# A graph layer on one core: the softmax operations of a batch spread over more VectorE places, its transposes moved, the sums one step later

## The chip, the core and the metric

One core of one Trainium2 chip runs the whole kernel. The metric is the device time of one execution in microseconds; lower is better. A comparison of two versions of this kernel tells apart differences of about 1%.

## What is computed

The reference, cut to what matters, for 100,000 nodes of 128 features and 50,000 edges that are sorted by their target `dst`:

```
z_node = x @ Wn.T                      # 100000 x 128
z_edge = edge_attr @ We.T              # 50000 x 128, from 64 features
logits = z_node[src] @ a_src + z_node[dst] @ a_dst + z_edge @ a_e
e      = leaky_relu(logits, 0.2)
alpha  = softmax of e over the edges that share a dst
h      = segment_sum(alpha[:, None] * z_node[src], dst)
out    = layernorm(x + h)              # over the 128 features
```

## The kernel before

The nodes are cut into 782 tiles of 128; six tiles make a unit, so there are 131 units (0 to 130; the last has two tiles). For each unit four windows of up to 128 edges are handled, since edges are sorted by target and each group of three tiles has at most two windows.

A prologue (to about 100 us) scores the edges, finds where each window starts and fills index tables. After it the kernel is one software pipeline, written out by hand: five engines run the same loop over steps `t` (155 of them, `STEPS`), and each does in step `t` its share for different units. Nothing is planned at run time; each engine's queue runs strictly in its order and semaphores hold it where data isn't there.

- GpSimd (POOL), `gather` (L373): four indirect DMAs per unit bring the source rows of its four windows into `src_rows`, a ring of 4 units. A gather waits only until TensorE has read the unit four back.
- TensorE (PE), `fast_tensor`: in step `t` it transposes the gathered rows of unit `t` (`pe_src`, L759), projects those of unit `t - 1` (`pe_project`, L774), multiplies match matrices for a sub-batch of six units when one is complete (`pe_b`, L839), and aggregates a unit that is some 15 units back (`pe_agg`, L954 and L959, 20 matmuls).
- ScalarE (ACT), `fast_scalar`: copies out of PSUM (`act_src` L766, `act_zs` L782, `act_y` L966), the Exp of the softmax (`act_exp`, L925), a Ln and an Exp per block for the layernorm (`act_root`, L1017 and L1019), and the normalisation (`act_norm`, L1028).
- VectorE (DVE), `fast_vector`: in step `t` six rounds `k` of a dot product per tile of unit `t` (`dve_dot`, L792), matches (`dve_match`, L823), statistics of the unit that was aggregated in step `t - 1` (`dve_stats`, L973) and selection matrices for the unit that is aggregated in step `t + 1` (`dve_select`, L942).
- SyncE (SP), `fast_sync`: loads of x (`load_x`, L367), of the relative indices (`load_rel`, L687), of the softmax rows, and the stores (`store`, L704).

The softmax is computed for a batch of 12 units at a time (the first batch has 7 units, the last 4): 48 windows lie in 48 rows of 128 edges. `rows_from` names the step T0 after the last unit of a batch (T0 = 7, 19, 31, ... 127, and 131). The text calls this step T0, the next T0+1 and so on. `dve_rows` has 13 parts: 0 `b_edge`, 1 `ab_cols`, 2 `pen`, 3 `zt`, 4 `z`, 5 `m_run`, 6 `m_seg`, 7 `z_sub`, then (after ScalarE's Exp) 8 `s_run`, 9 `s_seg`, then (after TensorE's transposes) 10 `sum_cols`, 11 `inv_cols`, 12 `w_cols`. Each part waits for the one before it. Where a part stands among VectorE's other work is set by `ROWS_AT`: a step has 24 places (4 in each round `k`: after the dot, after the match, after the statistics, after the selection), place 20 is in round 5 of step T0, place 24 is the first of T0+1, place 48 the first of T0+2, place 72 the first of T0+3. In `RSTD_AT` stand the places of the layernorm chain of a block of six units (`dve_rstd`, L984 to L1011); its first three parts precede ScalarE's `act_root`, the fourth (`square`, L997) waits for it.

TensorE takes part in the softmax at two points: `pe_ab_rows` (L920) turns `ab_cols` into rows in step T0+1, behind `pe_src`; `pe_softmax_cols` (L931, L933) turns `ex` and `s_seg` into columns, at the end of step T0+1, behind both aggregations of that step; its first transpose waits for `ex_ready`, its second for `sums_ready`. ScalarE's `act_exp` stands in step T0+1 between the normalisation of tiles 2 and 3 and the first copy of `act_y`.

`AGG` gives the step in which a unit is aggregated, `NORM` the one in which it is normalised. From the second batch on these are unit + 15 and unit + 23. Rings: `zs_ring` 16 units, `x_ring` 29 units; SyncE stores a unit one step after its `NORM` step and loads unit `t + 3` in step `t` into the slot of unit `t - 26`.

Of the kernel before, what the change touches and what calls it, by code (L numbers as in the profile page):

```python
# [39 lines left out]
def gnn_layer(nc, x, src, dst, edge, Wn, We, Wa, out):  # L40
# [22 lines left out]
    def windows(u):  # L63
        return 2 if u == TAIL else UW

    def tiles(u):
        return TAIL_TILES if u == TAIL else UT

    def groups(u):
        return 1 if u == TAIL else UG  # L70
# [18 lines left out]
    AGG = {}  # L89
    for k, batch in enumerate(batches):  # L90
        for u in batch:
            AGG[u] = max(AGG.get(u - 1, -1) + 1, batch[-1] + 4)
    blocks = [range(a, min(a + RB, NU)) for a in range(0, NU, RB)]
    block_of = {u: j for j, block in enumerate(blocks) for u in block}
    NORM = {}
# [6 lines left out]
    rows_from = {batch[-1] + 1: k for k, batch in enumerate(batches)}  # L102
# [10 lines left out]
    with ctx:  # L113
# [230 lines left out]
        def at_least(eng, sem, value):  # L344

            if value > 0:
                eng.wait_ge(sem, value)
# [328 lines left out]
        def v_norms(u):  # L676
            return 2 if NORM[u] >= NU and u != TAIL else 0
# [77 lines left out]
        def pe_src(pe, u):  # L755
            pe.wait_ge(src_in[u % GR], 16 * UW * (u // GR) + 16 * windows(u))
            at_least(pe, src_sb, u - 1)
            for w in range(windows(u)):
                last = nc.tensor.transpose(t_bank[u % 2][:, w * P:(w + 1) * P], src_rows[:, u % GR, w, :], ident[:, :])  # L759
            last.then_inc(src_ps, 1)  # L760
# [7 lines left out]
        def pe_project(pe, u, i):  # L768
            if i == 0:
                pe.wait_ge(src_sb, u + 1)  # L770
            at_least(pe, zs_sb, UG * (u - 1) + i + 1)
            for j in range(2):
                w = 2 * i + j
                last = nc.tensor.matmul(z_bank[i][:, j * (D + 1):(j + 1) * (D + 1)], src_t[:, u % 2, w * P:(w + 1) * P],  # L774
                                        wn_v[:, :], start=True, stop=True)
            last.then_inc(zs_ps, 1)
# [51 lines left out]
        def pe_b(pe, u):  # L828
            k = batch_of[u]
            s = sub_of[u]  # L830
            pe.wait_ge(b_split, 4 * (s + 1))
            pe.wait_ge(match_ready, u + 1)
            at_least(pe, w_ready, k)
            for w in range(windows(u)):
                i, j = divmod(w, 2)
                at = 3 * (UW * (u - batches[k][0]) + w)
                here = [m for m in (j, j + 1) if GT * i + m < tiles(u)]
                for m in here:
                    last = nc.tensor.matmul(row_bank[:, at:at + 3], match[:, u % MR, m - j, w * P:(w + 1) * P],  # L839
                                            b_three[:, s % 2, b_slot(u, GT * i + m), :],  # L840
                                            start=(m == here[0]), stop=(m == here[-1]))
            last.then_inc(b_ps, 1)
# [74 lines left out]
        def pe_ab_rows(pe, k):  # L917
            n = sum(windows(u) for u in batches[k])
            pe.wait_ge(ab_ready, k + 1)
            nc.tensor.transpose(row_bank[0:n, ROWS_COLS:ROWS_COLS + P], ab_cols[:, 0:n], ident[:, :]).then_inc(ab_row, 1)  # L920
# [6 lines left out]
        def pe_softmax_cols(pe, k):  # L927
            n = sum(windows(u) for u in batches[k])
            pe.wait_ge(ex_ready, k + 1)
            at_least(pe, w_ready, k)  # L930
            nc.tensor.transpose(row_bank[:, EX_COLS:EX_COLS + n], ex[0:n, :], ident[0:n, 0:n])  # L931
            pe.wait_ge(sums_ready, k + 1)
            nc.tensor.transpose(row_bank[:, SUM_COLS:SUM_COLS + n], s_seg[0:n, :], ident[0:n, 0:n]).then_inc(softmax_cols, 1)  # L933
# [13 lines left out]
        def pe_agg(pe, u, i):  # L947
            n = UG * u + i
            bank = y_bank[n % 3]
            last_tile = group_tiles(u) - 1  # L950
            at_least(pe, y_sb, n - 2)
            if i == 0:
                pe.wait_ge(select_ready, u + 1)
            nc.tensor.matmul(bank[:, 0:group_tiles(u) * D], ident[:, :],  # L954
                             x_tiles(u, GT * i, group_tiles(u)).rearrange("p k d -> p (k d)"), start=True, stop=False)
            for m, j in ((0, 0), (1, 0), (1, 1), (2, 1)):
                if m > last_tile:
                    continue
                last = nc.tensor.matmul(bank[:, m * D:(m + 1) * D], select[:, u % 2, 2 * i + j, (m - j) * P:(m - j + 1) * P],  # L959
                                        zs_ring[:, u % ZR, 2 * i + j, 0:D], start=False, stop=(m == last_tile and j == 1))  # L960
            last.then_inc(y_ps, 1)
# [7 lines left out]
        def dve_stats(v, u, k):  # L969
            j = block_of[u]  # L970
            if k % GT == 0:
                v.wait_ge(y_sb, UG * u + k // GT + 1)
            ins = nc.vector.bn_stats(bn6[:, j % 2, UT * (u - blocks[j][0]) + k, :], x_tiles(u, k).rearrange("p k d -> p (k d)"))  # L973
            if k == tiles(u) - 1:
                ins.then_inc(stats_done, 1)
# [68 lines left out]
        def fast_tensor(pe):  # L1044
            for t in range(STEPS):
                u = agg_at.get(t)
                if t < NU:
                    pe_src(pe, t)
                if t - 1 in rows_from:
                    pe_ab_rows(pe, rows_from[t - 1])  # L1050
                if 0 <= t - 1 < NU:
                    for i in range(groups(t - 1)):
                        pe_project(pe, t - 1, i)
                if 0 <= t - 1 < NU and t - 1 == subs[sub_of[t - 1]][-1]:
                    for b in subs[sub_of[t - 1]]:
                        pe_b(pe, b)
                if u is not None:
                    for i in range(groups(u)):
                        pe_agg(pe, u, i)
                if t - 1 in rows_from:  # L1060
                    pe_softmax_cols(pe, rows_from[t - 1])

        def fast_scalar(act):
            for t in range(STEPS):
# [20 lines left out]
                    act_y(act, u, 1)  # L1085

        PLACES = 4 * UT
        ROWS_AT = [20, 21, 22, 27, 28, 29, 30, 31, 38, 39, 49, 50, 51]
        RSTD_AT = [1, 2, 3, 12, 13, 14, 15]

        def fast_vector(v):
            def chains(t, at):
                for ago in range(3):
                    if t - ago in rows_from and at + ago * PLACES in ROWS_AT:
                        dve_rows(v, rows_from[t - ago], ROWS_AT.index(at + ago * PLACES))
                if t in rstd_from and at in RSTD_AT:
                    dve_rstd(v, rstd_from[t], RSTD_AT.index(at))

            for t in range(STEPS):
                sel, stat, n = agg_at.get(t + 1), agg_at.get(t - 1), norm_at.get(t)  # L1100
                split = sub_of[t] if t < NU and t == subs[sub_of[t]][-1] else None
                for k in range(UT):
                    if t < NU and k < tiles(t):
                        dve_dot(v, t, k)
                    chains(t, 4 * k)
                    if t < NU and k in (2, 4):
                        dve_match(v, t, k // 2 - 1)
                    chains(t, 4 * k + 1)
                    if stat is not None and k < tiles(stat):
                        dve_stats(v, stat, k)  # L1110
                    chains(t, 4 * k + 2)
                    if n is not None and tiles(n) - v_norms(n) <= k < tiles(n):
                        dve_norm(v, n, k)
                    if sel is not None and 0 <= k - 2 < windows(sel):
                        dve_select(v, sel, k - 2)
                    chains(t, 4 * k + 3)
                if split is not None:
                    for part in range(4):
                        dve_split(v, split, part)
                if t < VC - VP:  # L1120
                    for part in range(2):
                        dve_edges(v, VP + t, part)
                if t == VC - VP - 1:
                    v.wait_ge(edge_v_used, VC)
                    v.wait_ge(edge_rest_in, 16)
                    nc.vector.tensor_tensor_reduce(out=score_junk[0:ER, :], in0=edge_rest[0:ER, :], in1=v_edge[0:ER, :],
                                                   scale=1.0, scalar=0.0, op0=ALU.mult, op1=ALU.add,
                                                   accum_out=score_rest[0:ER, :]).then_inc(score_ready, 1)
# [330 lines left out]
```

## Time and profile before

| | us |
|---|---|
| median of 3 runs | 826.73 |
| the runs | 827.93, 826.73, 820.5 |
| the profiled execution, its own time | 826.83 |
| its span in the profile | 825.1 |
| granted TensorE clock, mean | 0.937 |

The span is the time from the first to the last instruction; the 1.7 us around it belong to the execution's own time. All instants below are microseconds from the span's start. A row of a timeline gives the start, the duration, the engine, the line, the operation with what it writes and reads, a count where equal instructions follow one another, and in square brackets the idle time ahead of it with its releaser.

### The profile page before, as it was taken

To read this page: it belongs to the slowest core of one execution; us is meant where nothing else is said; L and a number is where in the kernel's file an instruction comes from. 1 tells how busy PE (TensorE), PEld (TensorE's weight loads), DVE (VectorE), ACT (ScalarE), POOL (GpSimd) and SP (SyncE) were. 2 spreads that over 40 slices of the span, in tenths; PEclk is the share of its full clock that TensorE was granted. 3 is DMA by queue.
4 is the path that set the end of the run, shared out by engine and by line. 5 is a ranking of instruction groups with operands and counts; after the bars stand their busy time and mean duration, and the time that the engine had idled before them with its cause. 6 is when DMAs were issued, how large, how long until landed. Compare 5 with 4: busy or idle time off the path is not lost.

```text
span 825.1 us, 18757 instructions
## 1 busy us (share of the span) xinstructions
PE 695.4 (84%) x5460; PEld 604.7 (73%) x5460; DVE 723.8 (88%) x3692; ACT 572.9 (69%) x1484; POOL 537.4 (65%) x557
## 2 busy tenths in 40 slices
PE   6963426788988988998999999988998999999892
PEld 5953326677877877887887887877887887887671
DVE  3788434889989999999999999989999999998994
ACT  2222103268468878888888888878888888886678
POOL 3477457777777777777777777777777777760000
PEclk9998555896999999999999999999999999999997
DMA  8887739436567997988987987987997987972336
GB/s 265 272 239 219 197 75 280 121 81 185 150 183 207 253 233 200 257 240 215 250 239 221 251 245 211 253 211 216 250 241 213 250 250 207 257 193 79 95 116 196
DMA packets 246695, 171.54 MB, mean 208 GB/s; under 512 B 16691, under 2 KB 236208, under 8 KB 246560
## 3 DMA queue, kind: packets, MB, share of 16 engines
q1 hardware_dynamic: 228592, 130.66, 56.4%
q0 software_dynamic: 17424, 35.73, 17.7%
q10 hardware_dynamic: 576, 3.93, 1.3%
q8 instruction: 45, 0.74, 0.4%
q14 instruction: 58, 0.48, 0.2%
HBM read 117.88 MB, written 52.79 MB: 207 GB/s over the span
## 4 chain that ended last, share of the span: by engine, by line
POOL 31%; DVE 23%; PE 18%; issue 12%; DMA 9%; SPq 4%; ACT 3%; ACTq 0%; DVEq 0%; POOLq 0%
POOL src_rows L373 29%; PE y_bank L959 7%; PE y_bank L954 6%; DVE select L942 5%; DVE junk L792 4%; DVE bn L973 4%; SPq L367 4%; PE z_bank L774 2%; DVE match L823 2%; DMA rel_bc<-rel_rows 2%; DMA src_rows<-in_x,src_cols 2%; ACT x_ring L1028 2%; PE t_bank L759 2%; DVE x_ring L577 1%; PE row_bank L839 1%
## 5 line engine op out<-in xcount | busy, mean ns | idle before, releaser
L373 POOL DMA_INDIRECT src_rows<-in_x,src_cols x522 | 509.3, 976 | 159.3 <-issue 156.7
L959 PEld LDWEIGHTS y_bank<-zs_ring,select 128*128 128x128 f32 x2086 | 278.8, 194 | 71.1 <-issue 3.9
L1028 ACT ACTIVATE x_ring<-x_ring,shift,rstd 128x128 f32<-128x128 f32 x736 | 317.3, 486 | 0.6 <-DVE shift L1011 0.6
L959 PE MATMUL y_bank<-zs_ring,select 128*128 128x128 f32 x2086 | 279.2, 277 | 0.0
L954 PE MATMUL y_bank<-x_ring,ident 128*128 128x384 f32 x520 | 220.0, 505 | 24.5 <-DVE select L942 24.0
L973 DVE BATCH_NORM_STATS2 bn<-x_ring 128x6 f32<-128x128 f32 x780 | 218.4, 283 | 7.2 <-ACT x_ring L966 6.6
L792 DVE CUSTOM_DVE_ANT_0 junk<-x_ring,v_dst_row 128x128 bf16<-128x128 f32 x780 | 214.9, 279 | 1.6 <-issue 1.1
L942 DVE TENSOR_SCALAR select<-node_iota,rel_cols,w_cols 128x256 f32<-128x256 f32 x522 | 213.6, 409 | 1.3 <-PE y_bank L959 1.2
L966 ACT ACTIVATE x_ring<-y_bank 128x384 f32<-128x384 f32 x260 | 126.5, 487 | 114.3 <-PE y_bank L959 113.1
L774 PE MATMUL z_bank<-wn_v,src_t 128*128 128x129 f32 x1044 | 148.8, 289 | 1.4 <-ACT zs_ring L782 1.4
L774 PEld LDWEIGHTS z_bank<-wn_v,src_t 128*128 128x128 f32 x1044 | 137.1, 205 | 1.8 <-issue 1.6
L766 ACT ACTIVATE src_t<-t_bank 128x512 f32<-128x512 f32 x131 | 77.9, 595 | 80.2 <-PE t_bank L759 80.0
L759 PE MATMUL t_bank<-ident,src_rows 128*128 128x128 f32 x522 | 85.3, 289 | 47.3 <-DMA src_rows<-in_x,src_cols 47.3
L823 DVE TENSOR_SCALAR match<-rel_bc,tile_node 128x512 bf16<-128x512 f16 (+1 forms) x262 | 92.3, 352 | 28.9 <-DMA rel_bc<-rel_rows 28.9
L954 PEld LDWEIGHTS y_bank<-x_ring,ident 128*128 128x128 f32 x520 | 80.4, 195 | 30.6 <-issue 21.4
L759 PEld LDWEIGHTS t_bank<-ident,src_rows 128*128 128x128 f32 x522 | 63.5, 148 | 51.2 <-DMA src_rows<-in_x,src_cols 50.5
L782 ACT ACTIVATE zs_ring<-z_bank 128x258 f32<-128x258 f32 x261 | 87.3, 377 | 7.2 <-PE z_bank L774 6.8
L792 DVE DVE_READ_ACCUMULATOR2_ANT b_node<- 128x1 f32 x782 | 61.0, 78 | 0.2 <-issue 0.2
L839 PE MATMUL row_bank<-b_three,match 128*128 128x3 bf16 x1043 | 29.9, 165 | 17.7 <-DVE b_three L815 17.7
L839 PEld LDWEIGHTS row_bank<-b_three,match 128*128 128x128 bf16 x1043 | 28.5, 97 | 21.2 <-DVE b_three L815 21.0
L501 PEld LDWEIGHTS y_bank<-v_edge,src_t 128*128 128x128 f32 x120 | 27.5, 333 | 0.2 <-ACT src_t L549 0.2
L549 ACT ACTIVATE src_t<-t_bank 128x512 f32<-128x512 f32 (+1 forms) x16 | 9.1, 571 | 24.4 <-PE t_bank L489 24.4
(141 smaller groups left out, 316.0 us busy)
## 6 DMA issues: line engine op xcount, KB each, us to landing
x_ring<-in_x SPq DMA_DIRECT2D x130, 384.0 KB, 5.7
out<-x_ring SPq DMA_DIRECT2D x130, 384.0 KB, 4.6
rel_bc<-rel_rows SPq DMA_DIRECT2D x130, 128.0 KB
x_ring<-in_edge_attr SPq DMA_DIRECT2D x9, 960.0 KB, 5.6
src_rows<-in_x,src_cols POOLq DMA_INDIRECT x522
x_ring<-in_edge_attr ACTq DMA_DIRECT2D x4, 960.0 KB, 6.1
rows_ring<-window_rows SPq DMA_DIRECT2D x10, 48.4 KB
window_rows<-x_ring SPq DMA_DIRECT2D x2, 195.0 KB, 5.5
```

The source lines that it names most:

```text
L373: pool.indirect_dma_start(out=src_rows[:, u % GR, w, :], out_offset=None, in_=x[:, :], in_offset=bass.IndirectOffsetOnAxis(ap=src_cols[:, ...
L759: last = nc.tensor.transpose(t_bank[u % 2][:, w * P:(w + 1) * P], src_rows[:, u % GR, w, :], ident[:, :])
L774: last = nc.tensor.matmul(z_bank[i][:, j * (D + 1):(j + 1) * (D + 1)], src_t[:, u % 2, w * P:(w + 1) * P], wn_v[:, :], start=True, stop=True)
L782: nc.scalar.activation(zs_ring[:, u % ZR, 2 * i:2 * i + 2, :].rearrange("p w d -> p (w d)"), z_bank[i][:, 0:2 * (D + 1)], ACT.Copy).then_i ...
L792: ins = nc.vector.tensor_tensor_reduce(out=junk[:, k, :], in0=x_tiles(u, k).rearrange("p k d -> p (k d)"), in1=v_dst_row[:, :], scale=1.0, ...
L823: ins = nc.vector.tensor_single_scalar(match[:, u % MR, m, 0:n], rel_bc[:, u % RR, 0:n], tile_node[:, m:m + 1], op=ALU.is_equal)
L942: ins = nc.vector.tensor_scalar(select[:, u % 2, w, :], node_iota[:, 1:2 * P + 1], rel_cols[:, g, j:j + 1], w_cols[:, k % 4, at:at + 1], A ...
L954: nc.tensor.matmul(bank[:, 0:group_tiles(u) * D], ident[:, :], x_tiles(u, GT * i, group_tiles(u)).rearrange("p k d -> p (k d)"), start=Tru ...
L959: last = nc.tensor.matmul(bank[:, m * D:(m + 1) * D], select[:, u % 2, 2 * i + j, (m - j) * P:(m - j + 1) * P], zs_ring[:, u % ZR, 2 * i + ...
L966: nc.scalar.activation(x_tiles(u, GT * i, group_tiles(u)).rearrange("p k d -> p (k d)"), y_bank[n % 3][:, 0:group_tiles(u) * D], ACT.Copy) ...
L973: ins = nc.vector.bn_stats(bn6[:, j % 2, UT * (u - blocks[j][0]) + k, :], x_tiles(u, k).rearrange("p k d -> p (k d)"))
L1028: ins = nc.scalar.activation(tile, tile, ACT.Identity, scale=rstd[:, j % 2, at:at + 1], bias=shift[:, j % 2, at:at + 1])
```

## The change

Three things are edited. The units are aggregated one step later (and, since `NORM`, `rstd_from` and `STEPS` are derived from `AGG`, statistics, layernorm chain, normalisation and stores too; there are 156 steps). `pe_softmax_cols` moves from the end of step T0+1 to step T0+2, behind that step's `pe_src` and `pe_project` and ahead of its `pe_b` and `pe_agg`. The 13 parts of `dve_rows` get other places: in T0 stands part 0, in T0+1 parts 1 to 7, in T0+2 parts 8 and 9, in T0+3 parts 10 to 12; before, T0 had parts 0 to 2, T0+1 parts 3 to 9 and T0+2 parts 10 to 12. `act_exp` and `pe_ab_rows` stay where they are.

```
-            AGG[u] = max(AGG.get(u - 1, -1) + 1, batch[-1] + 4)
+            AGG[u] = max(AGG.get(u - 1, -1) + 1, batch[-1] + 5)
...
                     for i in range(groups(t - 1)):
                         pe_project(pe, t - 1, i)
+                if t - 2 in rows_from:
+                    pe_softmax_cols(pe, rows_from[t - 2])
                 if 0 <= t - 1 < NU and t - 1 == subs[sub_of[t - 1]][-1]:
                     for b in subs[sub_of[t - 1]]:
                         pe_b(pe, b)
                 if u is not None:
                     for i in range(groups(u)):
                         pe_agg(pe, u, i)
-                if t - 1 in rows_from:
-                    pe_softmax_cols(pe, rows_from[t - 1])
...
-        ROWS_AT = [20, 21, 22, 27, 28, 29, 30, 31, 38, 39, 49, 50, 51]
+        ROWS_AT = [20, 24, 26, 31, 35, 38, 41, 44, 55, 59, 73, 75, 77]
...
-                for ago in range(3):
+                for ago in range(4):
```

## Rows read from the trace of the kernel before

**Rows 1.** The page's busy times: engine, us, share of the span, instructions.
```profile
PE 695.4 (84%) x5460; PEld 604.7 (73%) x5460; DVE 723.8 (88%) x3692; ACT 572.9 (69%) x1484; POOL 537.4 (65%) x557
```

**Rows 2.** The page's chain that ended last, by engine.
```profile
POOL 31%; DVE 23%; PE 18%; issue 12%; DMA 9%; SPq 4%; ACT 3%; ACTq 0%; DVEq 0%; POOLq 0%
```

**Rows 3.** Waits over the span: waiter, awaited, us in total, times, longest.
```profile
POOL src_rows L373 <- issue: 156.7, 514, 0.3
...
POOL src_rows L373 <- PE t_bank L759: 2.6, 8, 0.4
```

**Rows 4.** Timeline of POOL: the last gather of unit 31 and of unit 127.
```profile
236.47 0.94 POOL L373 DMA_INDIRECT src_rows<-in_x,src_cols  x1 [0.30 <-issue]
...
725.79 0.95 POOL L373 DMA_INDIRECT src_rows<-in_x,src_cols  x1 [0.30 <-issue]
```

**Rows 5.** Timeline of DVE, steps T0 = 103 to T0+1, and step 115's start.
```profile
611.56 0.29 DVE L792 CUSTOM_DVE_ANT_0 junk<-x_ring,v_dst_row 128x128 bf16<-128x128 f32 x1
...
615.30 0.30 DVE L851 TENSOR_REDUCE b_edge<-row_bank 128x48 f32<-128x144 f32 x1
615.64 0.31 DVE L864 TENSOR_TENSOR ab_cols<-b_edge,zs_ring 128x20 f32<-128x20 f32 x2
...
618.62 0.28 DVE L894 TENSOR_TENSOR z_sub<-z,m_seg 48x128 f32<-48x128 f32 x1
...
621.08 0.41 DVE L901 TENSOR_TENSOR_SCAN s_seg<-rows_ring,s_run 48x128 f32<-48x128 f32 x1
621.41 0.26 DVE L792 CUSTOM_DVE_ANT_0 junk<-x_ring,v_dst_row 128x128 bf16<-128x128 f32 x1
...
672.07 0.31 DVE L792 CUSTOM_DVE_ANT_0 junk<-x_ring,v_dst_row 128x128 bf16<-128x128 f32 x1
```

**Rows 6.** Timeline of ACT in step T0+1 = 104.
```profile
619.30 0.31 ACT L925 ACTIVATE ex<-z_sub 48x128 f32<-48x128 f32 x1
619.50 0.48 ACT L966 ACTIVATE x_ring<-y_bank 128x384 f32<-128x384 f32 x1
```

**Rows 7.** Timeline of PE in step T0+1 = 104.
```profile
616.54 0.27 PE L920 MATMUL row_bank<-ident,ab_cols 128*48 128x128 f32 x1
...
620.71 0.26 PE L931 MATMUL row_bank<-ident,ex 48*128 48x48 f32 x1
621.54 0.26 PE L933 MATMUL row_bank<-ident,s_seg 48*128 48x48 f32 x1 [0.57 <-DVE s_seg L901]
```

**Rows 8.** Timelines of DVE and PE in step 112, with a layernorm chain.
```profile
656.46 0.28 DVE L792 CUSTOM_DVE_ANT_0 junk<-x_ring,v_dst_row 128x128 bf16<-128x128 f32 x1
...
659.83 0.20 DVE L997 TENSOR_TENSOR square<-root 128x36 f32<-128x36 f32 x1 [0.43 <-ACT root L1019]
```
```profile
656.87 0.60 PE L759 MATMUL t_bank<-ident,src_rows 128*128 128x128 f32 x4
...
658.20 0.81 PE L954 MATMUL y_bank<-x_ring,ident 128*128 128x384 f32 x2
```

**Rows 9.** Busy times by window: PE, PEld, DVE, ACT, POOL; PEclk, DMA share, GB/s.
```profile
755.75:759.15 3.40, 3.40 (x14) 2.79 (x13) 2.20 (x12) 0.49 (x1) 0.00 (x0) 0.50 0.21 67
302.00:305.40 3.40, 1.94 (x18) 1.75 (x17) 3.30 (x20) 1.62 (x4) 2.49 (x4) 1.00 0.89 229
```

**Rows 10.** Timeline of PE in the tail: first aggregation matmuls of steps.
```profile
754.22 0.83 PE L839 MATMUL row_bank<-b_three,match 128*128 128x3 bf16 x27 [1.45 <-DVE b_three L815]
...
765.24 0.89 PE L954 MATMUL y_bank<-x_ring,ident 128*128 128x384 f32 x2 [1.39 <-DVE select L942]
...
770.04 0.81 PE L954 MATMUL y_bank<-x_ring,ident 128*128 128x384 f32 x2
...
784.09 0.81 PE L954 MATMUL y_bank<-x_ring,ident 128*128 128x384 f32 x2
...
787.16 0.83 PE L954 MATMUL y_bank<-x_ring,ident 128*128 128x384 f32 x2
```

**Rows 11.** The page's DMA issues: KB each, median us from issue to landing.
```profile
out<-x_ring SPq DMA_DIRECT2D x130, 384.0 KB, 4.6
```

More of the change, by code:

```diff
@@ L91, in gnn_layer @@
         for u in batch:
-            AGG[u] = max(AGG.get(u - 1, -1) + 1, batch[-1] + 4)
+            AGG[u] = max(AGG.get(u - 1, -1) + 1, batch[-1] + 5)
     blocks = [range(a, min(a + RB, NU)) for a in range(0, NU, RB)]
@@ L1053, in fast_tensor @@
                         pe_project(pe, t - 1, i)
+                if t - 2 in rows_from:
+                    pe_softmax_cols(pe, rows_from[t - 2])
                 if 0 <= t - 1 < NU and t - 1 == subs[sub_of[t - 1]][-1]:
@@ L1059, in fast_tensor @@
                         pe_agg(pe, u, i)
-                if t - 1 in rows_from:
-                    pe_softmax_cols(pe, rows_from[t - 1])
         def fast_scalar(act):
@@ L1087, in gnn_layer @@
         PLACES = 4 * UT
-        ROWS_AT = [20, 21, 22, 27, 28, 29, 30, 31, 38, 39, 49, 50, 51]
+        ROWS_AT = [20, 24, 26, 31, 35, 38, 41, 44, 55, 59, 73, 75, 77]
         RSTD_AT = [1, 2, 3, 12, 13, 14, 15]
@@ L1092, in chains @@
             def chains(t, at):
-                for ago in range(3):
+                for ago in range(4):
                     if t - ago in rows_from and at + ago * PLACES in ROWS_AT:
```

## Prediction

> **What bounds the kernel now.** I read the page's busy times first. VectorE is busy 88% and TensorE 84% of the span, GpSimd only 65% [rows 1]; the reader might stop at VectorE. The chain that ended last gives GpSimd the largest share, 31%, and VectorE 23% [rows 2]. The waits tell why: between two gathers GpSimd has 0.3 us that it owes to nobody (514 times, 156.7 us), and for TensorE to free the ring of gathered rows it waited 2.6 us in all [rows 3]. So a gather costs 0.95 + 0.30 = 1.25 us, and GpSimd runs at its own pace. From the last gather of unit 31 to that of unit 127 it took 725.79 - 236.47 = 489.3 us for 8 batches, 61.2 us each [rows 4]. Undisturbed, the other engines are a little quicker: VectorE began step 103 at 611.56 and step 115 at 672.07, 60.5 us for one batch [rows 5]. Two floors thus lie 0.7 us apart. A saving on VectorE in the middle of the kernel is worth nothing as long as the gathers come every 61.2; a loss counts only by what it exceeds 0.7 us a batch, but then in every batch. Behind the last gather comes a tail (from about 750 to 825 us) in which nothing hides anything: TensorE aggregates the last 16 units at one per 787.16 - 784.09 = 3.07 us [rows 10], then ScalarE normalises the rest. The sum below is made on the profiled execution, 826.8 us with 825.1 of span; the median of the runs is 826.7, so nothing is added for it.
>
> **VectorE, the spread places.** `ab_cols` waits for `b_edge` right ahead of it: b_edge ends at 615.60 and ab_cols starts at 615.64. Where the next instruction needs nothing of the one ahead it starts early: s_seg ends at 621.49, the dot behind it starts at 621.41 [rows 5]. So a dependent neighbour costs 0.04 + 0.08 = 0.12 us, say 0.11. Before, four of the 13 parts stand so (1 behind 0, 5 behind 4, 7 behind 6, 12 behind 11); after, none. That is 4 x 0.11 = 0.44 us per batch. Bounds: nothing, and 12 x 0.12 = 1.4 if all parts paid.
>
> The Trainium skill says otherwise ("VectorE: DVE Perf Modes", section "The DRAIN you can't avoid"): every VectorE operation is followed by a flush of the pipe, and a semaphore after each costs nothing extra. By it this edit would save 0.0 instead of 0.44 us; the rows above speak against it, and I go by the rows. The sum is not touched, since the gathers hide the saving anyway.
>
> **ScalarE, the Exp.** `act_exp` keeps its place in step T0+1, but what it waits for, `z_sub`, moves from place 31 (round 1) to place 44 (round 5). Queued behind it on ScalarE are both `act_y` copies and two normalisations; the next step's `dve_stats` waits for the first copy. Before, the Exp takes 0.31 and the copy follows, 0.48 [rows 6], so 0.8 us after z_sub the copy is there. VectorE gets from place 44 to the statistics of the next step in about 0.5 (round 5's statistics and selection, then one dot). I put the stall at 0.3 us per batch, between 0 and 0.8. The second copy, about 2.2 us after z_sub, is wanted in round 3 only, some 3 us after.
>
> **TensorE, the transposes.** `pe_ab_rows` is hardly touched: ab_cols comes one place into T0+1, when TensorE has just finished `pe_src` of that step. 0 to 0.3 us late, I take 0. The second transpose is another matter. Before, the first stands 620.71 - 616.54 = 4.17 us behind pe_ab_rows and TensorE then idles 0.57 us for s_seg [rows 7]. After, TensorE has `pe_src` and `pe_project` ahead of it too, 658.20 - 656.87 = 1.33 us [rows 8]; so it is there 5.5 us after pe_ab_rows. s_seg is later by more. Before, it ends 621.49 - 615.95 = 5.5 us after ab_cols, with 18 places between; after, 35 places lie between. Twenty places without a chain took 615.30 - 611.56 = 3.74 us [rows 5], so 17 more are 3.2 us; less the saved waits, that makes 8.3 to 8.8. TensorE waits 8.3 - 5.5 - 0.3 (the first transpose) = 2.5 us, and behind the waiting instruction are queued both aggregations of T0+2, and behind these the next step's `pe_src` and `pe_project`, whose copies by ScalarE precede `act_root`. The wait itself costs little: TensorE is busy 84% of the span and has that time over [rows 1], and the aggregations of T0+2 are wanted only in T0+3. But it carries TensorE's lag to T0+4, where the layernorm chain now stands. In step 112 TensorE began `pe_src` 0.41 us behind VectorE's first dot (656.87 against 656.46) and VectorE idled 0.43 us for the root [rows 8]. After, TensorE begins T0+4 some 0.5 us behind: 0.3 to 1.0 us of stall, I take 0.6. Before, that chain fell in T0+3 with TensorE ahead, and cost no wait.
>
> **The clock.** This is what decides. TensorE idled 1.45 us ahead of 754.22 [rows 10] and from 755.75 its granted clock was 0.50, the level of 1.2 GHz; around an idle time as long, at 302 to 305 us, it stayed at 1.00, 2.4 GHz [rows 9]. After the 1.39 us ahead of 765.24 the aggregation of that unit took 770.04 - 765.24 = 4.80 us against 3.07 [rows 10]: a price of 1.7 us. So 1.4 us idle sometimes brings the lower level and sometimes not; the wait of 2.5 us that comes in each T0+2 is longer. I take it that it does so in half of the batches at least, and that 1.6 of the 1.7 us reach VectorE by the root in T0+4, for TensorE is late there already.
>
> The skill's page "TensorE: Matmul & The Clock Gate", section "Loop structure matters more than you think", has the same: a loop in which matmuls wait between bursts runs them cold. The trace agrees at 754 and 765 us. By that rule taken strictly every batch pays, which is the third rival.
>
> **Sum per batch.** With the clock held: 60.5 - 0.44 + 0.3 + 0.6 = 61.0, just under the gathers' 61.2, so nothing is lost and 0.2 is caught up. With the lower level: 61.0 + 1.6 = 62.6, 1.4 over the gathers. Eight batches (T0 = 31 to 115) lie between the gathers of unit 31 and 127; four with and four without give 4 x 1.4 - 4 x 0.2 = +4.8. TensorE has some lag on the gathers already, which absorbs 0.4. Steady part: +4.4 us.
>
> **One step later.** The kernel starts to aggregate one step later, which the gathers hide at the front, and has one unit more to aggregate in the tail: +3.07 [rows 10]. Against it: the layernorm chain leaves step 130, so `pe_b` of the last batch no longer waits 1.45 us and the low clock from 755.75 [rows 9] goes, -1.5. The last batch's chain stands in steps 131 to 134, though, and TensorE has in the tail only the two aggregations per step, so that it waits longer for s_seg ahead of the aggregation that began at 765.24: 3.5 instead of 2.3 us, +1.2, and again with the lower clock after. Tail: +2.8, between -3 and +5. SyncE: a load now waits for a store issued one step before it instead of two; a store lands in 4.6 us [rows 11], a step is 5.0, and the load is wanted three steps later: 0, at most 1 us. Extra places in `chains` are a Python loop and cost nothing.
>
> **Forecast:** 826.8 + 4.4 + 2.8 = 834.0 us.
>
> **Rivals.** (1) The clock holds, or ScalarE's and VectorE's order absorbs the lag: the gathers remain the floor and only the tail is left, 826.8 + 2.8 = 829.6. For it: at 302 us 1.46 us of idle left the clock at 1.00. Against: none of the idle times in the rows is as long as 2.5. (2) On the other side, faster: the tail is the place, and its waits the mechanism. Steps 131 to 133 lose 1.7 + 1.7 us to the low clock and 2.3 to the wait for the chain's end. If spreading takes away both spells of low clock and the wait at 765, that is -5.7 - 1.4 (step 131 starts that much earlier without the layernorm chain ahead) + 3.07 = -4.0: 822.8. It decides if the gap ahead of the aggregation of step 133 falls under 1.4 us. Against: s_seg stands later in its step than before. (3) Every batch pays: 8 x 1.4 + 2.8, and another 1.6 at T0 = 127, is +15.6: 842.4. (4) The change doesn't spread anything because VectorE stalls at `zt` anyway: then all is as in (1).
>
> **Chances.** Forecast 0.50 (its own range 830 to 839), (1) and (4) together 0.27, (2) 0.10, (3) 0.13. A difference under 1%, 8.3 us, can't be told from none. Slower by more (over 835.0): 0.42 of the forecast's half and all of (3), 0.34. Faster by more (under 818.5): the far end of (2), 0.03. Same: 0.63. The range goes to 824 and 842.
>
> **What would show it.** Right: POOL's gathers of unit 31 to 127 still 61.2 us per batch; an idle of TensorE of 2 to 3 us ahead of L933 in every batch, longer than 0.57; PEclk 0.50 in a window of several T0+2 steps; a wait of `square` for the root in T0+4; no back-to-back softmax parts on VectorE; one aggregation more behind 750 us. Wrong: a mean clock that has not fallen from 0.937; TensorE's wait for s_seg under 1 us; VectorE's batch under 60.5 us with gathers no longer the floor; or a tail that is shorter than before.

## The result, and the profile after

The changed kernel took 840.03 us (median of 4 runs, 838.46 to 844.66) against 825.28 before (median of 4); the ratio is 1.020, interval 1.017 to 1.023. It is slower by 14.8 us, where 7.3 were forecast. Beside the experiments the kernel before ran 19 to 28 times each with medians of 826.2 to 826.9 us; against those the change is 1.6 to 1.7% slower, so what is counted below from 2.0% comes out up to 0.4 points too large. Its profiled execution took 838.46 us, with a span of 836.6, so in what follows 11.5 us of span are to be found, and the runs around it are a little slower still.

The page's busy times and chain, as in [rows 1] and [rows 2]:

```profile
PE 699.6 (84%) x5460; PEld 608.0 (73%) x5460; DVE 724.0 (87%) x3694; ACT 568.6 (68%) x1482; POOL 537.7 (64%) x557
...
PE 31%; DVE 30%; POOL 13%; DMA 8%; issue 8%; ACT 5%; SPq 4%; ACTq 0%; DVEq 0%; POOLq 0%
```

VectorE has as much to do as before (724.0 against 723.8 us) and TensorE 4 us more, with the same instructions. In the chain GpSimd has fallen from 31% to 13% and TensorE has risen from 18% to 31%: the gathers are no longer the floor. The waits say where TensorE's part is from:

```profile
ACT ex L925 <- DVE z_sub L894: 22.2, 11, 2.4
...
PE row_bank L933 <- DVE s_seg L901: 20.6, 10, 2.4
...
DVE square L997 <- ACT root L1019: 16.8, 22, 1.8
...
DVE bn L973 <- ACT x_ring L966: 12.2, 13, 2.0
...
POOL src_rows L373 <- PE t_bank L759: 4.1, 11, 1.0
```

TensorE waits for s_seg 10 times, 2.1 us on average, where one such wait was 0.57 [rows 7]. The batch T0 = 31 waits only 0.48 us; from T0 = 43 to 127 every batch waits 2.07 to 2.44, and the last one 1.81. GpSimd still waits for nearly nothing: 4.1 us in all. The timeline of POOL, last gathers of unit 31 and unit 127, as in [rows 4]:

```profile
236.73 0.94 POOL L373 DMA_INDIRECT src_rows<-in_x,src_cols  x1 [0.30 <-issue]
...
727.00 0.94 POOL L373 DMA_INDIRECT src_rows<-in_x,src_cols  x1 [0.31 <-issue]
```

That is 490.3 us for eight batches, 61.3 each, as before. But VectorE reached step 127 later. Its first dot there, before and after:

```profile
732.57 0.29 DVE L792 CUSTOM_DVE_ANT_0 junk<-x_ring,v_dst_row 128x128 bf16<-128x128 f32 x1
```
```profile
740.11 0.29 DVE L792 CUSTOM_DVE_ANT_0 junk<-x_ring,v_dst_row 128x128 bf16<-128x128 f32 x1
```

So 7.5 us of the loss arose before it, and 4.0 behind it (836.6 - 740.1 = 96.5 us against 825.1 - 732.6 = 92.5). Of the 7.5, 0.9 were there at step 31 already (241.09 against 240.23) and 6.7 arose in the eight batches T0 = 31 to 115. The timeline of PE in step T0+2 of the batch T0 = 55:

```profile
377.85 0.26 PE L931 MATMUL row_bank<-ident,ex 48*128 48x48 f32 x1
380.28 0.26 PE L933 MATMUL row_bank<-ident,s_seg 48*128 48x48 f32 x1 [2.17 <-DVE s_seg L901]
380.47 1.18 PE L954 MATMUL y_bank<-x_ring,ident 128*128 128x384 f32 x2
381.44 1.91 PE L959 MATMUL y_bank<-zs_ring,select 128*128 128x128 f32 x8
383.15 1.43 PE L954 MATMUL y_bank<-x_ring,ident 128*128 128x384 f32 x2
384.42 1.05 PE L959 MATMUL y_bank<-zs_ring,select 128*128 128x128 f32 x8
385.31 0.60 PE L759 MATMUL t_bank<-ident,src_rows 128*128 128x128 f32 x4
```

Behind the wait the aggregation of one unit takes from 380.47 to 385.31, 4.84 us, where the tail before had 3.07 [rows 10]. Windows that lie in the spells of low clock of this execution behind 300 us (columns as in [rows 9]):

```profile
319.50:322.90 3.40, 3.40 (x14) 2.79 (x13) 2.98 (x18) 1.25 (x3) 2.71 (x3) 0.51 0.82 205
381.00:384.40 3.40, 3.40 (x12) 2.52 (x11) 2.60 (x14) 1.53 (x5) 2.79 (x3) 0.50 0.75 217
442.40:445.80 3.40, 3.21 (x11) 2.52 (x12) 3.02 (x17) 1.44 (x5) 2.52 (x3) 0.50 0.97 283
626.70:633.50 6.80, 6.36 (x21) 5.06 (x22) 5.07 (x28) 2.94 (x9) 5.28 (x6) 0.50 0.69 200
691.60:695.00 3.40, 3.40 (x12) 2.69 (x11) 2.46 (x14) 1.39 (x4) 2.79 (x3) 0.50 0.76 217
753.00:756.40 3.40, 3.35 (x11) 2.65 (x12) 2.75 (x16) 1.34 (x5) 0.00 (x0) 0.50 0.22 68
773.50:776.90 3.40, 3.40 (x12) 2.79 (x12) 1.92 (x8) 0.03 (x2) 0.00 (x0) 0.50 0.29 92
```

The first six begin in step T0+2 of the batches T0 = 43, 55, 67, 103, 115 and 127, each around the end of a wait for s_seg (from 0.4 us ahead of it to 1.6 us behind it); the last is at the same wait of the last batch. A batch with such a spell is called hit below. The batches T0 = 79 and 91 have none, though TensorE idled as long there. T0 = 91:

```profile
565.97 0.26 PE L933 MATMUL row_bank<-ident,s_seg 48*128 48x48 f32 x1 [2.43 <-DVE s_seg L901]
566.15 0.91 PE L954 MATMUL y_bank<-x_ring,ident 128*128 128x384 f32 x2
```

How it reaches VectorE is seen in the batch T0 = 55. The timeline of DVE, its own start, the two waits in T0+3 and T0+4, the start of T0 = 67, the starts of steps 91 and 103 for a batch that wasn't hit, and the start of step 115:

```profile
367.23 0.31 DVE L792 CUSTOM_DVE_ANT_0 junk<-x_ring,v_dst_row 128x128 bf16<-128x128 f32 x1
...
383.92 0.29 DVE L973 BATCH_NORM_STATS2 bn<-x_ring 128x6 f32<-128x128 f32 x1 [0.80 <-ACT x_ring L966]
...
392.68 0.20 DVE L997 TENSOR_TENSOR square<-root 128x36 f32<-128x36 f32 x1 [1.06 <-ACT root L1019]
...
429.28 0.29 DVE L792 CUSTOM_DVE_ANT_0 junk<-x_ring,v_dst_row 128x128 bf16<-128x128 f32 x1
...
552.63 0.29 DVE L792 CUSTOM_DVE_ANT_0 junk<-x_ring,v_dst_row 128x128 bf16<-128x128 f32 x1
...
613.79 0.29 DVE L792 CUSTOM_DVE_ANT_0 junk<-x_ring,v_dst_row 128x128 bf16<-128x128 f32 x1
...
677.97 0.32 DVE L792 CUSTOM_DVE_ANT_0 junk<-x_ring,v_dst_row 128x128 bf16<-128x128 f32 x1
```

The batch that is hit takes 429.28 - 367.23 = 62.05 us, the other 613.79 - 552.63 = 61.16; 60.5 was the batch in [rows 5]. The batch with the spell of double length (T0 = 103) took 677.97 - 613.79 = 64.2. Of the other hit batches T0 = 67 and 115 took 62.4 and 62.1. T0 = 43 took 62.9, no more than the 63.0 of the same batch before, so a hit isn't paid in every batch.

### The profile page after: what moved, and what is told of

Same layout as the page of the kernel before. It is cut to its first block, busy times and chain, and to the rows that moved or that the text cites. A ratio compares the mean times of both kernels' runs of the same rounds, so it can differ in the third digit from the quotient of the medians.

```text
span 836.6 us, 18757 instructions
## 1 busy us (share of the span) xinstructions
PE 699.6 (84%) x5460; PEld 608.0 (73%) x5460; DVE 724.0 (87%) x3694; ACT 568.6 (68%) x1482; POOL 537.7 (64%) x557
## 3 DMA queue, kind: packets, MB, share of 16 engines
q0 software_dynamic: 17424, 35.73, 16.8%
## 4 chain that ended last, share of the span: by engine, by line
PE 31%; DVE 30%; POOL 13%; DMA 8%; issue 8%; ACT 5%; SPq 4%; ACTq 0%; DVEq 0%; POOLq 0%
PE y_bank L959 13%; POOL src_rows L373 11%; PE y_bank L954 10%; DVE select L942 8%; DVE junk L792 5%; DVE bn L973 5%; SPq L367 4%; PE z_bank L774 3%; ACT x_ring L1028 3%; DVE match L823 3%; PE t_bank L759 3%; DMA src_rows<-in_x,src_cols 2%; DMA rel_bc<-rel_rows 2%; PE row_bank L839 1%; DVE x_ring L577 1%
## 5 line engine op out<-in xcount | busy, mean ns | idle before, releaser
L959 PEld LDWEIGHTS y_bank<-zs_ring,select 128*128 128x128 f32 x2086 | 283.2, 197 | 72.5 <-issue 6.5
L959 PE MATMUL y_bank<-zs_ring,select 128*128 128x128 f32 x2086 | 283.5, 280 | 0.0
L954 PE MATMUL y_bank<-x_ring,ident 128*128 128x384 f32 x520 | 222.7, 511 | 13.2 <-DVE select L942 12.8
L973 DVE BATCH_NORM_STATS2 bn<-x_ring 128x6 f32<-128x128 f32 x780 | 218.4, 283 | 12.8 <-ACT x_ring L966 12.2
L942 DVE TENSOR_SCALAR select<-node_iota,rel_cols,w_cols 128x256 f32<-128x256 f32 x522 | 216.1, 414 | 3.0 <-PE y_bank L959 2.8
L792 DVE DVE_READ_ACCUMULATOR2_ANT b_node<- 128x1 f32 x782 | 60.9, 78 | 0.2 <-issue 0.2
L501 PE MATMUL y_bank<-v_edge,src_t 128*128 128x2 f32 x120 | 25.7, 335 | 0.0
```

Of the source, the lines that this page charges most:

```text
L792: ins = nc.vector.tensor_tensor_reduce(out=junk[:, k, :], in0=x_tiles(u, k).rearrange("p k d -> p (k d)"), in1=v_dst_row[:, :], scale=1.0, ...
L942: ins = nc.vector.tensor_scalar(select[:, u % 2, w, :], node_iota[:, 1:2 * P + 1], rel_cols[:, g, j:j + 1], w_cols[:, k % 4, at:at + 1], A ...
```

## The experiments

Theory: the moved second transpose leaves TensorE idle 2.1 us ahead of the aggregations of T0+2; often its clock then falls, it comes late, and each such batch is over the gathers' pace. Rivals: the wait alone; the Exp in front of ScalarE's copies; the later sums; VectorE's spread as such.

**Filling the idle.** Eighteen transposes whose results nobody reads:

```
             nc.tensor.transpose(row_bank[:, EX_COLS:EX_COLS + n], ex[0:n, :], ident[0:n, 0:n])
+            for _ in range(18):
+                nc.tensor.transpose(row_bank[:, SUM_COLS + R:SUM_COLS + R + P], ident[:, :], ident[:, :])
             pe.wait_ge(sums_ready, k + 1)
```

> The changed kernel, with 18 more 128-column transposes on TensorE between the two transposes of pe_softmax_cols, into columns of the row bank that nobody reads: TensorE works (about 2 us) where it idled 2.4 us for s_seg. Nothing that matters ends earlier. Theory of the clock (the idle of T0+2 lowers TensorE's clock, and that makes TensorE late): no spell of PEclk 0.50 left in the batches T0 = 43 to 115, batches of VectorE all near 61.0 us, the gathers the floor again, about 830 us (+0.5% on before). Rival, the wait itself (both aggregations queued behind it) is what costs: VectorE batches of 62 to 64 us as in the changed kernel, 838 to 842 us (+2%).

Measured: 830.22 us, ratio 1.006 (1.004 to 1.008). Of the 2.0% of the change 1.4 points are gone, by work added; straight from 840.03 us it is 9.8 us, 1.2%. The timeline of PE in the batch T0 = 91:

```profile
562.33 2.18 PE L933 MATMUL row_bank<-ident 128*128 128x128 f32 x18
564.85 0.26 PE L935 MATMUL row_bank<-ident,s_seg 48*128 48x48 f32 x1 [0.33 <-DVE s_seg L901]
565.03 0.91 PE L956 MATMUL y_bank<-x_ring,ident 128*128 128x384 f32 x2
```

s_seg is as late as in the changed kernel and the aggregations start no sooner, but they run at the higher clock. One spell is left in T0 = 31 (at 271.0 us, where TensorE had waited 2.72 us for a gather); from T0 = 43 until after the last aggregation there is none, and from T0 = 43 to 115 the batches take 60.9 to 61.2 us. The clock costs 1.2 to 1.4 points. The wait itself, with everything queued behind it, costs little: the next kernel, which has no such wait, is 0.8 us faster, which is within the noise.

**The transposes behind the aggregations.** In `fast_tensor`:

```
                     for i in range(groups(t - 1)):
                         pe_project(pe, t - 1, i)
-                if t - 2 in rows_from:
-                    pe_softmax_cols(pe, rows_from[t - 2])
...
                         pe_agg(pe, u, i)
+                if t - 2 in rows_from:
+                    pe_softmax_cols(pe, rows_from[t - 2])
```

> The changed kernel with pe_softmax_cols at the end of step T0+2, behind both aggregations, instead of ahead of them; w_cols stay in T0+3. s_seg is then ready or nearly so when TensorE gets there: wait for s_seg under 0.5 us in place of 2.1, no low clock in the batches, the lag of TensorE in T0+3 and T0+4 as in before. Theory: batches of VectorE at or under 61.0, the gathers are the floor, only the tail's extra aggregation remains, 828 to 830 us (+0.3 to +0.5%). Rival (the spread places on VectorE and the Exp in front of ScalarE's copies are what costs): 836 us or more.

Measured: 829.44 us, ratio 1.005 (1.003 to 1.007). In the trace no wait of TensorE for s_seg stands out any more (none over 0.3 us), and there is no low clock between 300 us and the end of the aggregations. As the theory has it: the spread and the Exp alone don't make the 2%.

**Only the later sums.** `batch[-1] + 5` in the kernel before, nothing else.

> The kernel before with the one edit of the sums: units are aggregated one step later, the softmax operations and transposes stay at their old places. It prices the extra aggregation of the tail and the shift of the layernorm chain to T0+4. Theory: batches of 60.5 us, gathers the floor, tail longer by one aggregation, +3 us: 828 to 830 us (+0.4%). Rival (the front hides nothing, or the rings of x and zs get too tight): +6 us or more, with waits on stores or DMA.

Measured: 828.03 us, ratio 1.002 (0.9995 to 1.004). That is at the low end of the forecast, and not told apart from no difference. Its step 127 starts on VectorE at 732.15 and its span is 825.7, so its tail takes 93.6 us against 92.5, about 1.0 more. That is a net figure: of the two spells of low clock in the tail before (755.7 and 766.0 us) only one is left, at 763.1, and pe_b of the last batch waits 0.19 instead of 1.45 us. So one aggregation more wasn't priced by itself here.

**The old places, the new transposes.**

```
-        ROWS_AT = [20, 24, 26, 31, 35, 38, 41, 44, 55, 59, 73, 75, 77]
+        ROWS_AT = [20, 21, 22, 27, 28, 29, 30, 31, 38, 39, 73, 75, 77]
```

> The changed kernel with the old places for parts 0 to 9 of the softmax (20, 21, 22, 27, 28, 29, 30, 31, 38, 39) and the new ones for parts 10 to 12 (T0+3): pe_softmax_cols stands behind the projection of T0+2, but s_seg is there long before. Theory (the moved transposes harm only through the wait for the late s_seg): wait for s_seg near 0, no low clock, 828 to 830 us (+0.4%), the four back-to-back waits on VectorE (0.44 us per batch) hidden by the gathers. Rival (the spreading is harmless or a gain, the new place of the transposes is what costs): 836 us or more.

Measured: 826.42 us, ratio 1.000 (0.998 to 1.002). The later sums and the transposes behind the projection are both in it, and it is no slower than the kernel before; 828 to 830 were expected. TensorE's waits for s_seg are gone, and between 300 and 760 us there is no low clock. The new place of the transposes harms through the late s_seg alone. Beside it stand the filled idle and the transposes behind the aggregations, 0.6 and 0.5% slower than the kernel before with the clock held from T0 = 43 on. So the spread places, or the later Exp that goes with them, cost about half a per cent by another way than the clock. Which way isn't shown.

**A smaller dose of idle.** In the changed kernel `55, 59` becomes `49, 51`.

> The changed kernel with s_run and s_seg at places 49 and 51 instead of 55 and 59 (same step T0+2): a dose in between, TensorE's wait for s_seg should fall from 2.1 us to 1.0 to 1.4. Theory (the length of the idle ahead of the aggregations decides whether the clock falls): few or no spells of PEclk 0.50 in T0+2, batches near 61.0 us, 829 to 832 us. Rival (cost in proportion to the wait): about half of the loss stays, 833 to 835 us.

Measured: 829.30 us, ratio 1.002 (0.999 to 1.005). The timeline of PE, T0 = 55:

```profile
377.04 0.26 PE L931 MATMUL row_bank<-ident,ex 48*128 48x48 f32 x1
377.71 0.26 PE L933 MATMUL row_bank<-ident,s_seg 48*128 48x48 f32 x1 [0.41 <-DVE s_seg L901]
```

The wait is at most 1.0 us (5.2 us in 9 waits, 0.6 on average) and there is no low clock from 200 us until the last aggregation is over. The loss is gone but for 0.2%. The dose came out smaller than planned, though, a quarter of the 20.6 us instead of about half. A cost in proportion to the wait would leave a quarter of the 2.0%, 0.5%, and the interval just reaches that. So this run doesn't exclude that rival; the filled idle does, where s_seg came as late and 9.8 us were gone.

**The Exp last.** `act_exp` of step T0+1 behind the second `act_y`.

> The changed kernel with act_exp at the end of ScalarE's step T0+1, behind both copies of act_y, instead of ahead of them. The changed kernel's trace has ScalarE idle 22.2 us for z_sub in 11 waits. Theory (that wait costs VectorE about 0.3 us per batch through the statistics, and little else): wait of bn for ScalarE's copy shorter by 2 to 4 us in all, the Exp not late for s_run, TensorE's wait for s_seg and the low clock as in the changed kernel: 836 to 840 us. Rival (ScalarE held up in front of its copies is what makes TensorE late and the kernel slow): 830 us or less.

Measured: 836.00 us, ratio 1.012 (1.008 to 1.016). ScalarE's idle for z_sub falls from 22.2 to 2.6 us, VectorE's wait for the copies from 12.2 to 8.5. Two batches are hit in this profile (506 and 690 us); a spell at 308 us stands behind a wait of 2.64 us for a gather. TensorE's wait for s_seg is as in the changed kernel (20.1 us). The order on ScalarE isn't the main cause; whether the 4.0 us between 840.0 and 836.0 are its share or fewer hits by chance, one profile of each can't tell.

**The root later.** In the changed kernel:

```
-        RSTD_AT = [1, 2, 3, 12, 13, 14, 15]
+        RSTD_AT = [1, 2, 3, 17, 18, 19, 21]
```

> The changed kernel with the last four parts of the layernorm chain at places 17, 18, 19 and 21 of their step instead of 12, 13, 14, 15, some 1 us later on VectorE. Theory (TensorE's lag behind the wait and the low clock reaches VectorE at the root of T0+4): wait of square for the root down from 16.8 us to under 6, batches of VectorE shorter by up to 1 us, while the spells of low clock stay; 832 to 837 us. If VectorE then waits for the same lag elsewhere (selection or statistics), the root was only the first door: 838 to 842 us.

Measured: 833.65 us, ratio 1.008 (1.005 to 1.010). Five batches in this profile are hit. The waits:

```profile
DVE bn L973 <- ACT x_ring L966: 19.7, 29, 1.5
...
DVE square L997 <- ACT root L1019: 4.6, 8, 0.9
```

The root's door is nearly closed (4.6 for 16.8 us), part of the lag comes in by the copies instead (19.7 for 12.2), and 6.4 us are won. That doesn't show that the low clock's lag goes through the root. With the clock held, in the run with the filled idle, VectorE still waits 12.3 us for the root and 6.0 for the copies, against 16.8 and 12.2 in the changed kernel, and 12.3 and 13.2 in its second execution below. And in the changed kernel the hit batches T0 = 55, 67, 103 and 115 wait for a copy in T0+3 (0.80, 1.23, 1.34 and 0.94 us) where the spared ones wait for none, while the root's wait in T0+4 is 0.71 to 1.06 us there against 0.27 and 0.44 in the spared ones. The larger part of the lag comes by the copies; moving the root also took away waits that have nothing to do with the clock. This profile is the slowest of its runs (837.3 us), where another thing comes in: its gathers took 735.01 - 238.44 = 496.6 us from unit 31 to 127, 62.1 per batch. Its hit batches take 61.9 to 62.2 us, the pace of its gathers, so this profile doesn't tell what a hit costs with the later root.

```profile
238.44 0.94 POOL L373 DMA_INDIRECT src_rows<-in_x,src_cols  x1 [0.30 <-issue]
...
735.01 0.94 POOL L373 DMA_INDIRECT src_rows<-in_x,src_cols  x1 [0.30 <-issue]
```

**The spread alone, in the kernel before.**

```
-        ROWS_AT = [20, 21, 22, 27, 28, 29, 30, 31, 38, 39, 49, 50, 51]
+        ROWS_AT = [20, 22, 23, 27, 28, 30, 32, 34, 38, 39, 49, 50, 52]
```

> The kernel before with its softmax parts only slightly spread, so that no part stands right behind the one it waits for (places 20, 22, 23, 27, 28, 30, 32, 34, 38, 39, 49, 50, 52), s_seg and the transposes where they were, and the sums not later. Theory: VectorE saves 0.3 to 0.4 us per batch (59.9 to 60.2 where no gather is waited for), which the gathers' 61.2 us hide: 824 to 827 us, no difference that can be told. Rival (VectorE is the floor): 10 batches x 0.4 = 4 us, 822 us.

Measured: 831.21 us, ratio 1.004 (1.002 to 1.007). Neither expectation had it slower. Step 79 starts at 491.13 and step 91 at 551.22, 60.1 us where the same batch took 60.2 before; T0 = 115 took 60.3 for 60.5. That is 0.15 us less each, where 0.3 to 0.4 were expected and where undisturbed batches of the one profile before differ by 0.26, so the saving isn't shown. The rest of this profile shows gathers at 61.5 us per batch and VectorE waiting longer for the rows of `ab_cols` (9.1 us in 9 waits, before 5.7 in 5), since TensorE comes to T0+1 from a wait for a gather more often. The slowdown is small but the times bear it out (ten runs of 828.8 to 833.7 us against a median of 826.9 before), and it fits the half per cent above; whether the slower gathers belong to this version or to this execution stays open.

**The premise.** The kernel before with dots over 32 features:

```
-                out=junk[:, k, :], in0=x_tiles(u, k).rearrange("p k d -> p (k d)"), in1=v_dst_row[:, :],
+                out=junk[:, k, 0:32], in0=x_tiles(u, k).rearrange("p k d -> p (k d)")[:, 0:32], in1=v_dst_row[:, 0:32],
```

> The kernel before, but VectorE's dot products read only 32 of the 128 features (780 dots shorter by some 0.08 us each, about 60 us of VectorE work in all; the target term of the logits is then incomplete, so three quarters of that sum are left out). It tests the premise that the gathers are the floor of the kernel before. Theory: GpSimd's pace stays at 61 us per batch, so TensorE waits for gathers much more often and the time falls by the little that VectorE's lag behind the last gather is worth, 1 to 5 us: 821 to 826 us. Rival (VectorE, busy 88%, is the floor): 5 us per batch less, 780 to 790 us.

Measured: 822.46 us, ratio 0.994 (0.991 to 0.997). The page's busy times and its waits:

```profile
PE 697.3 (85%) x5460; PEld 608.0 (74%) x5460; DVE 660.5 (80%) x3692; ACT 571.5 (70%) x1484; POOL 539.1 (66%) x557
```
```profile
PE t_bank L759 <- DMA src_rows<-in_x,src_cols: 63.9, 25, 14.5
```

VectorE does 63 us less and the kernel is 4 us faster. Its gathers took 721.56 - 235.08 = 486.5 us from unit 31 to 127, 60.8 per batch. The gathers are the floor of the kernel before; the busiest engine isn't.

**The change once more.**

> The changed kernel once more, unaltered, for a second look at its spells of low clock. Theory (whether the idle of T0+2 brings the low clock is a matter of chance from one batch and one execution to the next): other batches are hit than in the first look, each hit batch 1.0 us or more longer than the 61.0 of a batch that isn't hit, and the time of the execution goes with the number hit: 836 to 845 us. Rival (fixed by the program): the same batches, T0 = 43, 55, 67, 103, 115 and 127.

Measured: 835.19 us, one run, just under the 836 to 845 that were expected. Windows in its spells:

```profile
381.10:384.50 3.40, 3.18 (x10) 2.49 (x11) 3.06 (x17) 1.47 (x5) 2.56 (x3) 0.50 0.97 285
565.40:568.80 3.40, 3.03 (x10) 2.34 (x11) 3.21 (x17) 1.62 (x5) 2.71 (x3) 0.50 0.97 290
749.70:753.10 3.40, 3.09 (x10) 2.39 (x11) 3.02 (x17) 1.60 (x5) 0.00 (x0) 0.51 0.28 91
```

They belong to T0 = 55, 91 and 127. T0 = 91 was spared in the execution above; T0 = 43, 67, 103 and 115 are spared in this one, with waits for s_seg of 1.95 to 2.44 us. The hit batches T0 = 55 and 91 take 62.4 us each, the spared ones from T0 = 67 to 115 60.9 to 61.2. The last batch has its spell in both, and here one more, at 254.8 us, stands behind a wait of 2.49 us for a gather. The same program is hit in other batches from one execution to the next, and with three hits instead of six it took 3.3 us less.

**Both mends.** Parts 8 and 9 at 49 and 51, and `act_exp` last.

> The changed kernel with both mends: s_run and s_seg at places 49 and 51, and act_exp at the end of ScalarE's step T0+1. Theory: no low clock in the batches, the bn stall gone, batches at 60.7 to 61.0 us and so at the gathers' floor, the tail's extra aggregation left: 826.5 to 829 us, not faster than before. Rival (the change holds a gain that the clock and the Exp hid): 823 us or less. If the Exp now comes late for s_run at place 49, VectorE idles there: 829 to 832 us.

Measured: 828.53 us, ratio 1.003 (1.000 to 1.005). No low clock between 200 and 812 us, and no gain over the kernel before. Nothing of use is hidden under the loss.

## Why the prediction came out as it did

The direction held, and so did the main line: s_seg comes late, TensorE idles ahead of dense work, its clock falls in some batches and the lag reaches VectorE. The size was half. The result lies inside the range of 824 to 842, but outside the forecast's own 830 to 839, close to the third rival's 842.4, in which every batch pays.

- **The floor.** Predicted: the gathers at 61.2 us a batch, VectorE's saving worth nothing. Shown by the short dots.
- **The batch with the clock held.** Predicted 61.0 us, measured 60.9 to 61.2. That it came out is partly luck, since its terms were off. The Exp was to cost 0.3 by the first copy in T0+2, and VectorE has no wait for a copy in T0+2 in any batch of the profile. The root was to cost 0.6 in T0+4, and cost 0.27 and 0.44 in the two spared batches. The saving of 0.44 didn't show: the spread alone gave 0.15 us in two batches.
- **The dependent neighbours.** The price of 0.11 us each was not tested by itself. The same section of the Trainium skill that the prediction sets against its rows ("VectorE: DVE Perf Modes", "The DRAIN you can't avoid") says also that a next operation which isn't held starts earlier. With that [rows 5] agrees: the dot starts 0.08 us ahead of the end of s_seg. So page and rows stand less far apart than the prediction has it.
- **TensorE's wait.** Predicted 2.5 us in every batch, measured 2.1 on average (20.6 in 10) and up to 2.4; T0 = 31 waited only 0.48.
- **The price of the clock.** Predicted 62.6 us for a batch with low clock; measured 62.1 to 62.4 in T0 = 55, 67 and 115. A hit is cheaper than forecast by 0.2 to 0.5, except where the spell lasts twice as long (64.2).
- **How often.** This term failed: four batches of eight were taken, five of eight were hit and one of them doubly, and T0 = 127 besides. In the second execution it was two of the eight and T0 = 127. The steady part was 6.7 us instead of 4.4, and 0.9 had been lost before it, for which the sum has no term.
- **The tail.** Predicted +2.8 us, made of +3.07, -1.5 and +1.2; measured +4.0. The term -1.5 is the one that failed. That pe_b of the last batch no longer waits came true, but T0 = 127 took the low clock in its stead, so the tail has two spells as before; without that term the sum is 4.3. The later sums alone, where one spell did go, gave a tail longer by 1.0 us against 3.07 - 1.5 = 1.6. Each of these is one profile against one.
- **The doors.** The lag of a hit was to reach VectorE by the root in T0+4. This step failed: most of it came one step earlier, by the copies in T0+3 (0.80 us in the batch shown, where spared batches have none), and the root added 1.06 there against 0.27 and 0.44 in spared ones. Placing the root later won 6.4 us, part of it from waits that aren't the clock's.
- **The rule on the loop's structure** in "TensorE: Matmul & The Clock Gate" of the Trainium skill ("Loop structure matters more than you think") is about a loop with a long wait ahead of each matmul, which then runs cold; taken strictly, as in the third rival, it has every batch pay. Two batches with waits as long as the rest were spared (2.43 us each), and five in the second execution, so here it held as a risk and not as a certainty. Its time, 842.4, was nearer to the result than the forecast (2.4 us off against 6.0), but by luck in part: fewer batches paid than it has, and one paid double.

Open: the runs of the change reach from 838.5 to 844.7 and there is no profile of the slowest; its mean clock (0.950) was the highest of the four. That doesn't tell how often it was hit, since most of the low clock of an execution lies in the first 200 us and differs there from one to the next. For the same reason the prediction's sign of being wrong, a mean clock that hasn't fallen from 0.937, was no use (0.928 to 0.950 in the four runs). The pace of the gathers, 60.8 to 62.1 us a batch over the profiles here, may have made it slow; that was not shown for it.

## What to carry to other kernels

Before an instruction with a wait is put ahead of dense TensorE work, work out how long TensorE will idle there, not only whether it has that time to spare: here the idle was nearly free and the clock behind it cost 1.2 to 1.4%, while the kernels with the same instruction behind the dense work, or with its input 8 places earlier, were within 0.5 and 0.2% of the kernel before. Spreading dependent operations over a busy engine lengthens the chain for whoever waits at its end, so move the consumer with it. And where a slow stream of DMAs is the floor, savings on the busiest engine are hidden, and a lag is hidden too only as far as the slack between both reaches.

## What was not expected of the hardware

- Waits of 2.17 and 2.43 us ahead of the same work: one was followed by the clock of 1.2 GHz, the other wasn't, and the batches hit differ between two executions of one program. In the profiles here no batch from T0 = 31 to 127 has a spell at a wait for s_seg of 1.0 us or less. The only four waits of over 2.45 us for a gather between 240 and 800 us, in four profiles (2.46 to 2.72 us), came with a spell too.
- Adding 2.18 us of matmuls per batch whose results nobody reads made the kernel faster by 9.8 us, 1.2%.
- The last gather of unit 127 came 486.5 to 496.6 us after that of unit 31 in the thirteen profiles of before, after and the experiments, though GpSimd waited for TensorE at most 6 us in all: its pace differs by 2% between these profiles. From before to the slowest of them (the root later) the 7.3 us lie in the gathers' own durations (mean 969 against 988 ns). Two executions of the changed kernel agree (490.3 and 490.0), so whether the program or the execution sets it is open.
